# Mamba scan: scaled copies on ScalarE, the state's decay inside VectorE's addition, and another order on TensorE

**Trace summary.** The page is one execution under the profiler, slowest core; times in us unless marked ns, Lnnn a source line. Parts: engine busy times, 40 slices in busy tenths (PEclk is TensorE's granted clock), DMA queues, the critical chain, the costliest instruction groups (busy, mean ns, idle before and its releaser), DMA issues. The chain is left out here.

```text
span 2399.2 us, 65338 instructions; the slowest of 8 cores (2378.4 to 2399.2 us)
## 1 busy us (share of the span) xinstructions
PE 2157.4 (90%) x28051; PEld 1910.7 (80%) x28051; DVE 2166.4 (90%) x3134; ACT 1861.7 (78%) x2608; POOL 378.9 (16%) x407
## 2 busy tenths in 40 slices
PE   4099999999999999999999999965699999969999
PEld 4099999999999999999999999965466666644455
DVE  6899999999999999999999999968699999976266
ACT  5499999999999999999999999845466666643122
POOL 0000000100100010010001001002377777720000
PEclk8599999999999999999999999985699999989999
DMA  8565666565666666666755756013000000039500
GB/s 258 168 195 188 203 199 198 195 209 182 202 193 199 202 199 196 212 191 193 209 191 183 215 179 187 2 49 112 0 1 1 1 1 1 1 121 318 192 3 7
DMA packets 125707, 345.43 MB, mean 144 GB/s; under 512 B 12949, under 2 KB 39829, under 8 KB 124138
## 3 DMA queue, kind: packets, MB, share of 16 engines
q1 hardware_dynamic: 121818, 339.46, 44.7%
q10 hardware_dynamic: 3600, 1.79, 0.5%
HBM read 336.35 MB, written 4.85 MB: 142 GB/s over the span
## 5 line engine op out<-in xcount | busy, mean ns | idle before, releaser
L697 ACT ACTIVATE att_side<-gat_left,gat_right 128x1024 fp8e4<-128x1024 f32 x1320 | 1385.3, 1136 | 35.4 <-DVE att_sel L791 34.5
L811 PE MATMUL att_ps_v<-gat_vals,att_sel 128*128 128x132 f16 x16384 | 1139.5, 221 | 101.1 <-DVE att_sel L791 88.1
L811 PEld LDWEIGHTS att_ps_v<-gat_vals,att_sel 128*128 128x128 fp8e4 x16384 | 1003.8, 97 | 112.1 <-DVE att_sel L791 104.4
L819 PE MATMUL att_ps_v<-gat_vals,gat_mask 128*128 128x132 f16 x8192 | 702.0, 220 | 0.0
L791 DVE TENSOR_TENSOR att_sel<-att_side,gat_mask 128x1024 uint32<-128x1024 uint32 x512 | 628.0, 1230 | 14.4 <-issue 3.3
L819 PEld LDWEIGHTS att_ps_v<-gat_vals,gat_mask 128*128 128x128 fp8e4 x8192 | 538.3, 96 | 0.0
L775 DVE TENSOR_SCALAR att_side<-gat_left,att_neg_right 128x1024 uint8<-128x1024 f32 x728 | 524.6, 754 | 0.0
L150 DVE TENSOR_SCALAR gat_mask<-gat_adjr 128x2048 uint8<-128x2048 f32 (+1 forms) x273 | 317.6, 1164 | 21.3 <-DMA gat_adjr<-in_adj_w_dram 15.1
L141 POOL TENSOR_TENSOR gat_adjr<-gat_adjr,gat_ident 128x128 f32<-128x128 f32 x64 | 58.0, 910 | 1434.5 <-DMA gat_adjr<-in_adj_w_dram 1434.5
L1325 DVE SCALAR_TENSOR_TENSOR scan_cv<-scan_raw,ssm_cw,scan_cv 128x512 f32<-128x512 f32 x144 | 149.2, 1036 | 10.7 <-ACT scan_raw L1243 8.9
L1723 ACT ACTIVATE gnn_th<-gnn_ps_h 128x512 f32<-128x512 f32 (+1 forms) x48 | 28.6, 596 | 96.7 <-PE gnn_ps_h L1928 94.0
(11 more groups left out here) (289 smaller groups left out, 2248.1 us busy)
## 6 DMA issues: line engine op xcount, KB each, us to landing
gat_adjr<-in_adj_w_dram SPq DMA_DIRECT2D x512, 512.0 KB, 4.9
gnn_adjr<-in_adj_own_dram SPq DMA_DIRECT2D x16, 2048.0 KB, 12.3
gat_left<-left_t SPq DMA_DIRECT2D x120, 128.0 KB, 5.8
gat_mask<-in_x_dram SPq DMA_DIRECT2D x4, 1024.0 KB, 12.3
att_d<-att_att SPq DMA_DIRECT2D x8, 512.0 KB, 5.5
rows_xr<-in_x_dram SPq DMA_DIRECT2D x4, 1024.0 KB, 11.9
gnn_w<-in_w_t_dram SPq DMA_DIRECT2D x2, 1364.0 KB
gat_left<-left_t ACTq DMA_DIRECT2D x8, 128.0 KB, 8.3
```

The lines of the kernel that those rows point to most:

```text
L697: op = nc.scalar.activation(side[:, step % SIDE_RING, hh, j % ST, :], left[:, run % 2, hh, :], ACT.Sigmoid, bias=right[:, t, h:h + 1], sca ...
L811: nc.tensor.matmul(ps[:, b, hh * HC:(hh + 1) * HC], sel[:, step % SEL_RING, hh, i, b * P:(b + 1) * P].bitcast(F8), vals[:, k * ST + i, pai ...
L819: return nc.tensor.matmul(ps[:, b, 0:COLS].rearrange("p (h x) -> p h x", h=HP)[:, :, HC // 2:HC], masks.place(mask, w * NT + t).squeeze(1) ...
```

**Timings so far.**

| | before |
|---|---|
| time, median of 3 runs | 2397.04 us (2393.02 to 2398.21) |
| the profiled execution's own time | 2401.07 us |
| its span, slowest of 8 cores | 2399.2 us (2378.4 to 2399.2) |
| PE busy | 2157.4 us (90%) |
| DVE busy | 2166.4 us (90%) |
| ACT busy | 1861.7 us (78%) |
| POOL busy | 378.9 us (16%) |
| granted TensorE clock of the cores | 0.947 to 0.951 |

**Task.**

```python
x = x + _L0_gnn_ref(_layernorm(x, axis=-1), adj, L0_gnn_W, L0_gnn_a_l, L0_gnn_a_r, L0_gnn_bias)
x = x + _L0_ffn_ref(_layernorm(x, axis=-1)[None], L0_ffn_W_in, L0_ffn_conv_w, L0_ffn_conv_b, L0_ffn_dt_bias, L0_ffn_A_log, L0_ffn_D, L0_ffn_norm_w, L0_ffn_W_out, L0_ffn_W_lin, L0_ffn_b_lin)[0]
x = x + _L1_gnn_ref(_layernorm(x, axis=-1), adj, L1_gnn_W)
x = x + _L1_ffn_ref(_layernorm(x, axis=-1)[None], L1_ffn_router_w, L1_ffn_w1, L1_ffn_w2, L1_ffn_w3)[0]
...
# inside the Mamba2 block
            xBC = jax.nn.silu(conv)
            xh, Bmat, Cmat = jnp.split(xBC, [D_INNER, D_INNER + D_STATE], axis=-1)
...
            Lmat = jnp.exp(segsum(dA))
            xdt = xh * dtc[..., None]
            Y_diag = jnp.einsum('bcln,bcsn,bhcls,bcshp->bclhp', Cc, Bc, Lmat, xdt)
            decay_states = jnp.exp(A_cum[..., -1:] - A_cum)
            states = jnp.einsum('bcln,bhcl,bclhp->bchpn', Bc, decay_states, xdt)
            chunk_decay = jnp.exp(A_cum[..., -1])

            def step(h, inp):
                s, d = inp
                return (h * d[..., None, None] + s, h)
...
            Y_off = jnp.einsum('bcln,bchpn,bhcl->bclhp', Cc, prevs, jnp.exp(A_cum))
            Y = (Y_diag + Y_off + xh * D[:, None]).reshape(Bsz, L, D_INNER)
            Y = Y * jax.nn.silu(z)
            Y = Y * jax.lax.rsqrt(jnp.mean(Y * Y, axis=-1, keepdims=True) + EPS) * norm_w
            out = Y @ W_out
            return out @ W_lin + b_lin
```

**Patch.** ScalarE now makes `xdt` and `xd` itself, by four copies each (one a head) out of PSUM with a scale for each row, and copies B alone into `brow`. GpSimd keeps `dal` and `xdec`. `hd` is gone: VectorE computes state x decay + new state in four instructions, one a head. TensorE prepares chunk q + 1 and works off chunk q before it projects the output of chunk q - 2; ScalarE takes that output out a chunk later.

```diff
--- before.py
+++ after.py
@@ -1133,12 +1133,11 @@
             ex = s.sb("ex", [P, 2, HM, P])
             gm = s.sb("gm", [P, 2, P])
             mx = s.sb("mx", [P, 2, HM, P])
-            xrow = s.sb("xrow", [P, 2, DI + S])
+            brow = s.sb("brow", [P, 2, S])
             xdt = s.sb("xdt", [P, 2, DI])
             xdec = s.sb("xdec", [P, 2, DI])
             xd = s.sb("xd", [P, 2, DI])
             hs = s.sb("hs", [S, 2, DI])
-            hd = s.sb("hd", [S, DI])
             zt = s.sb("zt", [P, 2, DI])
             zs = s.sb("zs", [P, 2, DI])
             y = s.sb("y", [P, 2, DI])
@@ -1153,7 +1152,7 @@
             ps_z = s.ps("z", [P, BLK])
             ps_r = s.ps("r", [P, BLK])
             names = ("raw_ps raw_ready conv_done tanh_done xs_ready seg_ps dal_ready exp_done g_ps x_ps "
-                     "gm_ready mx_ready xrow_ready xdt_ready xdec_ready xd_ready yd_ps st_ps hd_ready hs_ready "
+                     "gm_ready mx_ready brow_ready xdt_ready xdec_ready xd_ready yd_ps st_ps hs_ready "
                      "z_ps zt_done zs_ready y_ready square_done yt_ps yt_ready out_ps yo_ready chain_conv "
                      "off_ready chain_y chain_end cleared rooted var_ready").split()
             sem = {n: s.sem(n) for n in names}
@@ -1195,37 +1194,20 @@
                     def scale_rows(i):
 
                         p = i % 2
-                        pool.wait_ge(sem["xrow_ready"], i + 1)
+                        pool.wait_ge(sem["xdt_ready"], i + 1)
                         if i >= 2:
 
-                            pool.wait_ge(sem["yd_ps"], i - 1)
-                            pool.wait_ge(sem["y_ready"], i - 1)
-                        rows = heads(xrow[:, p, 0:DI])
-                        nc.gpsimd.tensor_tensor(heads(xdt[:, p, :]), rows, per_head(dt[:, i, :]),
-                                                ALU.mult).then_inc(sem["xdt_ready"], 1)
-                        nc.gpsimd.tensor_tensor(heads(xd[:, p, :]), rows, per_head(dskip[:, :]),
-                                                ALU.mult).then_inc(sem["xd_ready"], 1)
-                        pool.wait_ge(sem["xdt_ready"], i + 1)
+                            pool.wait_ge(sem["st_ps"], i - 1)
                         nc.gpsimd.tensor_tensor(heads(xdec[:, p, :]), heads(xdt[:, p, :]),
                                                 per_head(decay[:, 1, i, :]), ALU.mult).then_inc(sem["xdec_ready"], 1)
 
                     nc.gpsimd.memset(raw[:, 0, :, 0:HALO], 0.0).then_inc(sem["cleared"], 1)
                     nc.gpsimd.memset(hs[:, :, :], 0.0).then_inc(sem["cleared"], 1)
-                    pool.wait_ge(sem["cleared"], 2)
                     segments(0)
-                    segments(1)
-                    scale_rows(0)
-                    for q in range(NT):
-
-                        if q > 0:
-                            pool.wait_ge(sem["hs_ready"], q)
-                        nc.gpsimd.tensor_tensor(heads(hd[:, :]), heads(hs[:, q % 2, :]),
-                                                decay[0:S, 2, q, :].unsqueeze(2).to_broadcast([S, HM, PM]),
-                                                ALU.mult).then_inc(sem["hd_ready"], 1)
-                        if q + 2 < NT:
-                            segments(q + 2)
-                        if q + 1 < NT:
-                            scale_rows(q + 1)
+                    for i in range(NT):
+                        if i + 1 < NT:
+                            segments(i + 1)
+                        scale_rows(i)
 
                 @block.scalar
                 def _(act):
@@ -1259,8 +1241,21 @@
                         nc.scalar.activation(ex[:, p, :, :].rearrange("p h l -> p (h l)"), ps_e[:, :],
                                              ACT.Exp).then_inc(sem["exp_done"], 1)
                         act.wait_ge(sem["x_ps"], i + 1)
-                        nc.scalar.activation(xrow[:, p, :], ps_x[:, 0:DI + S],
-                                             ACT.Copy).then_inc(sem["xrow_ready"], 1)
+                        if i >= 2:
+
+                            act.wait_ge(sem["yd_ps"], i - 1)
+                        for h in range(HM):
+                            cols = slice(h * PM, (h + 1) * PM)
+                            op = nc.scalar.activation(xdt[:, p, cols], ps_x[:, cols], ACT.Copy, scale=dt[:, i, h:h + 1])
+                        op.then_inc(sem["xdt_ready"], 1)
+                        if i >= 2:
+
+                            act.wait_ge(sem["chain_y"], 2 * (i - 1))
+                        for h in range(HM):
+                            cols = slice(h * PM, (h + 1) * PM)
+                            op = nc.scalar.activation(xd[:, p, cols], ps_x[:, cols], ACT.Copy, scale=dskip[:, h:h + 1])
+                        op.then_inc(sem["xd_ready"], 1)
+                        nc.scalar.activation(brow[:, p, :], ps_x[:, DI:DI + S], ACT.Copy).then_inc(sem["brow_ready"], 1)
 
                     def decay_state(q):
 
@@ -1297,8 +1292,8 @@
                             tanh(n, g)
                     prepare(0)
                     for q in range(NT):
-                        if q >= 2:
-                            take_out(q - 2)
+                        if q >= 3:
+                            take_out(q - 3)
                         for n, g in due(q, 2):
                             tanh(n, g)
                         if q + 1 < NT:
@@ -1308,6 +1303,7 @@
                         decay_state(q)
                         for n, g in due(q, 0):
                             take_group(n, g)
+                    take_out(NT - 3)
                     take_out(NT - 2)
                     finish(NT - 1)
                     take_out(NT - 1)
@@ -1378,9 +1374,14 @@
                                 between.pop(0)()
 
                         dve.wait_ge(sem["st_ps"], q + 1)
-                        dve.wait_ge(sem["hd_ready"], q + 1)
-                        nc.vector.tensor_tensor(hs[:, 1 - p, :], hd[:, :], ps_s[0:S, 0:DI],
-                                                ALU.add).then_inc(sem["hs_ready"], 1)
+                        if q > 0:
+                            dve.wait_ge(sem["hs_ready"], q)
+                        for h in range(HM):
+                            cols = slice(h * PM, (h + 1) * PM)
+                            op = nc.vector.scalar_tensor_tensor(out=hs[:, 1 - p, cols], in0=hs[:, p, cols],
+                                                                scalar=decay[0:S, 2, q, h:h + 1], in1=ps_s[0:S, cols],
+                                                                op0=ALU.mult, op1=ALU.add)
+                        op.then_inc(sem["hs_ready"], 1)
                         other()
                         other()
                         yy = y[:, p, :]
@@ -1455,10 +1456,10 @@
                         nc.tensor.matmul(ps_g[:, 0:P], bt[:, u, cols], ct[:, u, cols], start=True,
                                          stop=True).then_inc(sem["g_ps"], 1)
                         if i > 0:
-                            pe.wait_ge(sem["xrow_ready"], i)
-                        if i >= 3:
-
-                            pe.wait_ge(sem["yo_ready"], i - 2)
+                            pe.wait_ge(sem["brow_ready"], i)
+                        if i >= 4:
+
+                            pe.wait_ge(sem["yo_ready"], i - 3)
                         for g in range(2):
                             nc.tensor.transpose(ps_x[:, g * P:(g + 1) * P], xs[:, u, g, cols], ident[:, :])
                         nc.tensor.transpose(ps_x[:, DI:DI + S], bt[:, u, cols],
@@ -1476,7 +1477,7 @@
                         nc.tensor.matmul(ps_y[:, p, DI:2 * DI], ct[:, u, cols], hs[:, p, :], start=True, stop=True)
 
                         pe.wait_ge(sem["xdec_ready"], q + 1)
-                        nc.tensor.matmul(ps_s[0:S, 0:DI], xrow[:, p, DI:DI + S], xdec[:, p, :], start=True,
+                        nc.tensor.matmul(ps_s[0:S, 0:DI], brow[:, p, :], xdec[:, p, :], start=True,
                                          stop=True).then_inc(sem["st_ps"], 1)
 
                         pe.wait_ge(sem["mx_ready"], q + 1)
@@ -1502,7 +1503,7 @@
                         if r > 0:
                             pe.wait_ge(sem["yo_ready"], r)
 
-                        pe.wait_ge(sem["xrow_ready"], min(r + 3, NT))
+                        pe.wait_ge(sem["brow_ready"], min(r + 4, NT))
                         for g in range(2):
                             op = nc.tensor.matmul(ps_x[:, DI + S:DI + S + C], yt[:, r % 2, g * P:(g + 1) * P], wc[:, g, :],
                                                   start=(g == 0), stop=(g == 1))
@@ -1512,11 +1513,11 @@
                         project(n, g)
                     prepare(0)
                     for q in range(NT):
-                        if q >= 2:
-                            project_out(q - 2)
                         if q + 1 < NT:
                             prepare(q + 1)
                         work_off(q)
```

(2 more changed lines are left out.)

**Effect.** The kernel now needs 1.3% more time.

The changed kernel took 2434.65 us (median of 4 runs, 2416.75 to 2460.3) against 2397.62 us before; the ratio is 1.0127, 95% interval 1.009 to 1.0164. Some executions are slow ones, with a lower granted TensorE clock: the medians include them, the ratios leave them out, and the profiled execution of the changed kernel (2460.3 us) is one.

What follows compares the result with a forecast made beforehand. VectorE was taken to bound the scan at 6.45 us a chunk, falling to about 6.15; with the other engines close, 0.14 of the 0.3 us was kept, 64 x 0.14 = 9 us, giving 2388 us, range 2366 to 2405.

Steps and rivals of the forecast that it cites:

- VectorE sets the pace, with stalls behind GpSimd in its busy time: In the scan, VectorE, busy 49.2 of 50 us, bounds the chunk; it would fall to about 6.15 us.
- 1.37 us of stall a chunk: VectorE's convolution taps and y + xd, slowed while GpSimd runs; expected to fall by 0.6 to 0.7 us.
- the same reckoning: VectorE's stall counted as tap time above an estimated free 0.77 us, plus y + xd time above 0.41 us.
- The state's update, +0.4 us on VectorE: Four 64-column instructions replace one of about 0.4 us in VectorE's state update, adding an estimated 0.4 us.
- ScalarE, 5.95 us a chunk and a loop of 6.2 us: ScalarE's work grows from 4.35 by 1.6 us; its loop from convolution to next tap from about 4.6 to 6.2.
- The prediction's way to a slower kernel, 2409 us: ScalarE's loop: three chunks of four wait 0.25 us more, adding 12 us to 2397; chance of slower overall 0.20.
- TensorE needs 6.05 us whatever its order: TensorE's busy time in a scan chunk, 46.9/50 x 6.45 us, taken as needed in any order of its steps.
- The forecast gain of 9 us: Over the scan's 64 chunks, 0.14 us kept of the 0.3 us a chunk; chance of faster 0.62.

Runs made afterwards that it cites:

- the comparison at a nearly equal clock: The changed kernel measured once more with nothing edited, against the kernel before: 2415.63 us, ratio 1.008 (1.0053 to 1.0108).

**Why the prediction was wrong: TensorE's order was taken to be free.**

**The main cause.** The change makes three edits, and one of them, TensorE's new order, undoes what the other two gain. With ScalarE's scaled copies and the state's decay in VectorE's addition, but TensorE's order of before, the kernel took 2378.04 us (0.9916 of before). With TensorE's new order on top it is the changed kernel, 2415.63 us (1.008 of before) in the comparison at a nearly equal clock (0.945 to 0.947, 0.947 to 0.951 before), so the order costs about 1.6%; by the first comparison (1.0127), where the clock was lower, it would be 2.1%. Exchanging only its last two steps, so that TensorE turns (transposes) y(q - 1) before it projects the output of q - 2, gave 2381.21 us (0.9918), and the idle time of ScalarE before its copy of the turned y fell from 22.9 us in 29 chunks to 0.6 in 33. In the changed kernel the projection waits for the last of ScalarE's nine copies out of the same PSUM tile (16.1 us in 200), the turn waits behind the projection, and ScalarE waits for the turn: 22.9 us in 200, and 23.1 us in the profile at the clock of 0.945. A chunk became 6.60 to 6.68 us instead of 6.37; with the turn first it is 6.00 us. How much of the turn's delay is the projection's wait and how much the projection's own time (0.75 us a chunk) no run separates.

**VectorE sets the pace, with stalls behind GpSimd in its busy time: right for the kernel before, the fall too small.** The forecast was that 1.37 us of stall a chunk fall by 0.6 to 0.7 us and VectorE's work to about 6.15 us. In the changed kernel y + xd took 420 ns instead of 1145 and a tap 963 instead of 1056. By the same reckoning, (0.963 - 0.77) x 64/29 + (0.420 - 0.41) = 0.44 us are left, a fall of 0.9 us. VectorE was busy 174.0 of 200 us, 0.87 x 6.68 = 5.8 us a chunk, and no longer set the pace: it waited 11.4 us for the y that ScalarE decays.

**Which VectorE instructions stall.** y + xd and the taps, both inputs in SBUF, took up to 1.8 us in the kernel before, where GpSimd works beside them (y + xd 0.41 us where it does not), while y + the PSUM tile stayed at a mean of 0.41 to 0.42 us in every kernel. GpSimd pays too: its segment operand took 1031 ns before and 1565 in the changed kernel. In "SBUF — State Buffer", section "Who interferes with whom", the Trainium skill says that a VectorE instruction with two SBUF inputs contends with a GpSimd instruction that reads SBUF, and that one with at most one such input, outside the two-port modes, does not. The traces agree.

**The state's update, +0.4 us on VectorE: right.** Four instructions took 0.84 us together where one took 0.40. The edit alone was still a gain, 2392.14 us (0.9939), as it takes a GpSimd instruction of 0.94 us away. The Trainium skill, in "VectorE: DVE Perf Modes", section "The TRN2 errata", gives 120 cycles plus one a column at 0.96 GHz for a VectorE instruction from PSUM to SBUF. By that row an estimate for 64 columns is 192 ns each, 0.77 us for four; the trace has 0.84 us for these four, which read PSUM and SBUF.

**ScalarE, 5.95 us a chunk and a loop of 6.2 us: a danger was named there, but not this one, and both terms were too large.** Its busy time in the changed kernel is 164.1 of 200 us, 0.82 x 6.68 = 5.5 us a chunk, and with the turn first the whole chunk took 6.00 us, less than the 6.2 us given for the loop. The added copies are no loss by themselves: moved alone they gave 2386.88 us (0.9939). What they do is use up slack. ScalarE's wait for the convolution fell from 42.2 to 8.5 us in 200, so that little is left to take up a new wait in its loop. The prediction's way to a slower kernel, 2409 us, was that the copies themselves lengthen this loop, and not a wait for TensorE.

**TensorE needs 6.05 us whatever its order: this is the step that failed.** It counted TensorE's busy time and put what its order does to the others at nothing; the order cost about 1.6%, some 38 us. The diff had both signs: the projection's wait now named a copy one chunk later, and the turn, for which ScalarE waits, stood behind it. The order alone, put on the kernel before, gave 2399.74 us (ratio 1.0015, 0.9997 to 1.0032): there ScalarE's longer wait for the turned y, 28.7 us instead of 7.8, was for the most part taken out of its wait for the convolution, 27.1 us instead of 42.2. So it was harmless in the kernel that the prediction looked at, and harmful in the one that the other edits make. Nor was 6.05 us a floor: a chunk of the kernel before is 6.37 us by the squares and not 6.45, which makes it 5.98 us, and with the turn first a chunk took 6.00 us, of which TensorE was busy 47.7/50, 5.7 us, at a granted clock of 1.00 instead of 0.97.

**The time.** 2388 us was forecast, in a range of 2366 to 2405. The forecast gain of 9 us is smaller than the 0.8% (about 20 us) that the copies and the state bring without the new order. With the order, the scan lost 15 to 19 us instead. What the first comparison shows beyond that came with a lower clock, whose cause stays open.

**What to carry to other kernels.**

When an edit fills an engine that had slack, look through its loop for every wait that the slack had hidden, and through the same diff for waits that were moved. Order an engine's independent steps by who waits for them: a result that a nearly full engine needs goes ahead of an output that nobody waits for, above all if that output itself waits for the full engine. Busy shares do not show this; the chunk grew although three of four engines became less busy.

**What the runs showed of the hardware beyond that.**

Taking instructions from GpSimd took 0.9 us of stall a chunk from VectorE where 0.6 to 0.7 us was forecast, and what is left of GpSimd's work matters by where it falls: with the copies moved and `hd`, GpSimd's decayed state, kept, y + xd was free of stalls (415 ns) while the taps were not (1104 ns); with `hd` gone and the copies kept on GpSimd, y + xd took 685 ns and the taps 924.

TensorE's granted clock was 1.00, its upper level of 2.4 GHz, in all four stretches of 50 us from 1750 to 1950 us with the turn first, where TensorE was busy 47.7 to 48.0 us of 50. In the same stretches of the changed kernel it was 0.96 to 0.97 in the profile at a clock of 0.945 over the whole run, with TensorE busy 45.3 to 46.6 us, and 0.90 to 0.97 in the first profile, with 44.7 to 45.7 us. With the state's edit alone it was 1.00 as well, against 0.97 to 1.00 in the kernel before. Part of the gains may lie there; no run separates the two.
